# Graph layer with gathers: the source list prepared after the table of B, edge lists loaded in two row ranges, 16 gather slots

### What does this kernel compute?

```python
h = jnp.maximum(_layernorm(x, axis=-1), 0.0)
x_j, x_i = h[src], h[dst]
msg = jnp.concatenate([x_i, x_j - x_i], axis=-1)      # 64
g = jax.nn.relu(msg @ W1 + b1)                        # 64
g = jax.nn.relu(g @ W2 + b2)                          # 128
g = jax.nn.relu(g @ W3 + b3)                          # 64
m = g @ W4 + b4                                       # 32
s = jax.ops.segment_sum(m, dst, num_segments=N_NODES)
cnt = jax.ops.segment_sum(jnp.ones((m.shape[0],)), dst, num_segments=N_NODES)
out = x + s / jnp.maximum(cnt, 1.0)[:, None]
```

### What was edited?

The ring has 16 slots instead of 8 (the loop body is unrolled over the slots, so it doubles, and 15 groups instead of 7 are gathered inside prep). The two casts of `src` move from the middle of the normalisation to behind it, and its eight transposes from step 7 to step 13 of the table of B, that is behind its last pair. The edge lists load as rows 0 to 95, rows 96 to 99 and the last row, instead of rows 0 to 99 and the last row. The squares use a buffer of two chunks.

```diff
-    U = 8
+    U = 16
     GP = U - 1
     GL = (G - U) // U
...
-            sq = psb("sq", [NP, NC * D])
+            sq = psb("sq", [NP, 2, CM * D])
...
-            R0 = 7
+            R0 = PN
...
+            def squares(k):
+
+                return sq[:, k % 2, 0:(CB[k + 1] - CB[k]) * D].rearrange("p (c d) -> p c d", d=D)
...
                 def load_ids(raw, arr, s):
-                    sp.dma_start(raw[0:QP - 1, :], arr[0:(QP - 1) * RL].rearrange("(q e) -> q e", e=RL)).then_inc(s, 16)
+                    for q0, q1 in ((0, 96), (96, QP - 1)):
+                        sp.dma_start(raw[q0:q1, :], arr[q0 * RL:q1 * RL].rearrange("(q e) -> q e", e=RL)).then_inc(s, 16)
                     sp.dma_start(raw[QP - 1:QP, 0:LAST], arr[(QP - 1) * RL:E].rearrange("(q e) -> q e", q=1)).then_inc(s, 16)
...
-                    if k in (2, 3):
-                        half = slice((k - 2) * RH, (k - 1) * RH)
-                        dve.wait_ge(src_in, 32)
-                        nc.vector.tensor_copy(src_raw[:, half], src_i[:, half]).then_inc(src_fp, 1)
...
-                dve.wait_ge(dst_in, 32)
+                dve.wait_ge(src_in, 48)
+                for half in (slice(0, RH), slice(RH, RL)):
+                    nc.vector.tensor_copy(src_raw[:, half], src_i[:, half]).then_inc(src_fp, 1)
+
+                dve.wait_ge(dst_in, 48)
```

More of the change, by code:

```diff
@@ L302, in square @@
                     act.wait_ge(cen_ready, k + 1)
-                    nc.scalar.activation(cols(sq, k), cols(cen, k), ACT.Square).then_inc(sq_ready, 1)
+                    nc.scalar.activation(squares(k), cols(cen, k), ACT.Square).then_inc(sq_ready, 1)
                 def deviation(k):
@@ L435, in sum_squares @@
                     dve.wait_ge(sq_ready, k + 1)
-                    nc.vector.tensor_reduce(st[:, 2, c], cols(sq, k), AX.X, ALU.add).then_inc(ssq_ready, 1)
+                    nc.vector.tensor_reduce(st[:, 2, c], squares(k), AX.X, ALU.add).then_inc(ssq_ready, 1)
                 def normalise(k):
```

### What does the profiler show before the change?

The page is one execution under the profiler, slowest core; times in us unless marked ns, Lnnn a source line. Parts: engine busy times, 40 slices in busy tenths (PEclk is TensorE's granted clock), DMA queues, the critical chain, the costliest instruction groups (busy, mean ns, idle before and its releaser), DMA issues. The chain is left out here.

```text
span 4179.6 us, 92300 instructions
## 1 busy us (share of the span) xinstructions
PE 4060.5 (97%) x27708; PEld 2786.3 (67%) x27708; DVE 1175.2 (28%) x2541; ACT 1629.7 (39%) x4107; POOL 3080.6 (74%) x3251
## 2 busy tenths in 40 slices
PE   5799999999999999999999999999999999999998
PEld 3577766666666666666666666666666666666666
DVE  4222222222222222222222222222222222222222
ACT  3344433333333333333333333333333333333334
POOL 3577777777777777777777777777777777777775
PEclk7899999999999999999999999999999999999998
DMA  4211111111111111111111111111111111111111
GB/s 129 48 29 29 29 29 29 29 28 29 28 29 29 28 29 29 29 29 29 29 28 29 29 29 29 29 28 29 29 29 29 29 29 29 28 29 29 29 29 32
DMA packets 199355, 132.74 MB, mean 32 GB/s; under 512 B 143046, under 2 KB 145435, under 8 KB 198882
## 3 DMA queue, kind: packets, MB, share of 16 engines
q0 software_dynamic: 103136, 105.82, 13.3%
q1 hardware_dynamic: 96102, 26.65, 2.9%
q10 hardware_dynamic: 96, 0.02, 0.0%
HBM read 120.97 MB, written 9.60 MB: 31 GB/s over the span
## 5 line engine op out<-in xcount | busy, mean ns | idle before, releaser
L148 POOL DMA_INDIRECT B_g<-B_tab,idx x3223 | 3059.2, 949 | 1035.3 <-issue 988.3
L698 DVE CAST OT<-bank 96x512 bf16<-96x512 f32 x806 | 553.6, 687 | 2621.9 <-PE bank L643 2621.9
L635 PE MATMUL bank<-ident,B_g 128*64 128x128 f32 x6448 | 899.8, 284 | 39.1 <-DMA B_g<-B_tab,idx 16.7
L626 PE MATMUL bank<-h,w 64*128 64x512 f32 x1612 | 911.5, 646 | 0.0
L612 PE MATMUL bank<-w,h 128*128 128x64 f32 x6448 | 897.3, 283 | 0.0
L635 PEld LDWEIGHTS bank<-ident,B_g 128*64 128x64 f32 x6448 | 739.3, 141 | 205.3 <-DMA B_g<-B_tab,idx 178.2
L612 PEld LDWEIGHTS bank<-w,h 128*128 128x128 f32 x6448 | 786.6, 192 | 99.9 <-issue 7.7
L667 ACT ACTIVATE h<-bank,b2c 128x512 f32<-128x512 f32 x806 | 553.8, 687 | 700.7 <-PE bank L626 700.7
L657 ACT ACTIVATE h<-bank 128x256 f32<-128x256 f32 x806 | 309.0, 383 | 1095.8 <-PE bank L612 1095.8
L672 ACT ACTIVATE h<-bank 64x512 f32<-64x512 f32 x806 | 475.7, 590 | 633.0 <-PE bank L635 633.0
L643 PE MATMUL bank<-ident,O 128*96 128x128 f32 x3224 | 535.5, 290 | 14.8 <-DVE O L693 14.8
(11 more groups left out here) (75 smaller groups left out, 688.6 us busy)
## 6 DMA issues: line engine op xcount, KB each, us to landing
B_g<-B_tab,idx POOLq DMA_INDIRECT x3223
A_w<-A_tab SPq DMA_DIRECT2D x806, 12.0 KB
A_tab<-A_p SPq DMA_DIRECT2D x2, 1125.0 KB
big<-zeros SPq DMA_DIRECT2D x5, 322.3 KB
big<-in_src SPq DMA_DIRECT2D x1, 1600.0 KB
big<-in_dst SPq DMA_DIRECT2D x1, 1600.0 KB
out_dram<-o_sb SPq DMA_DIRECT2D x10, 156.2 KB
B_tab<-B_sb SPq DMA_DIRECT2D x2, 750.0 KB
```

The source lines that it names most:

```text
L148: nc.gpsimd.indirect_dma_start(out=B_g[:, u, j, :], out_offset=None, in_=B_tab[:, :], in_offset=bass.IndirectOffsetOnAxis(ap=idx[:, u, j:j ...
L626: nc.tensor.matmul(z2[b][:, :], w2[:], h1[:, b, :], start=True, stop=True).then_inc(behind_dstready, 1)
L635: last = nc.tensor.matmul(z1[b][0:H1, j * P:(j + 1) * P], B_g[:, u, j, :], ident[:], start=False, stop=(j == T - 1))
L698: nc.vector.tensor_copy(OT[:, b, :], ot_ps[0:KA, :]).then_inc(otc_ready, 1)
```

### What were the times without the change?

| | |
|---|---|
| median of 3 runs | 4176.7 us (4173.81 to 4186.05) |
| profiled execution, its span | 4179.6 us |
| TensorE busy | 4060.5 us (97%) |
| GpSimd (POOL) busy | 3080.6 us (74%), of it 3059.2 us in 3223 gathers, mean 949 ns |
| GpSimd idle ahead of gathers | 1035.3 us, of it 988.3 us "issue" |
| ScalarE busy | 1629.7 us (39%) |
| VectorE busy | 1175.2 us (28%) |
| DMA, gathers (software queue) | 103136 packets, 105.82 MB, 13.3% of 16 engines |

### Faster or slower?

Run time went down by 0.58%.

| | before | after |
|---|---|---|
| median (4 runs each) | 4175.26 us | 4150.24 us |
| lowest and highest | 4168.52 and 4186.05 us | 4148.98 and 4153.12 us |
| ratio, 95% interval | | 0.9942 (0.9925 to 0.9959) |
| profiled execution, its span | 4179.6 us | 4147.2 us |
| POOL idle ahead of gathers | 1035.3 us | 1014.5 us |

The changed kernel is faster by 25 us, 0.58%; its profiled execution is 32.4 us shorter than that of before, which lay above the median of its runs. The first view is the source view of the gathers' line after the change; it answers to the earlier trace rows and shows what ended POOL's idle time (us, times) and who waited for the gathers.

The account below looks back on a forecast made before the run. The prediction took POOL's issue of the gathers to bound the kernel: 10 us from an earlier first gather plus 10 from less idle time minus 1 for dearer gathers, 19 to 20 us, from 4176.7 to 4157 us, between 4145 and 4173.

Parts of the forecast that it names:

- POOL's issue of the gathers sets the end: Whole loop: 3190 steps of 1.25 us each, a group of four 5.0 us, and TensorE keeps up.
- The first gather: POOL's start once B_tab is written: 58 us instead of 68.42, 10 us sooner.
- The lists spread over all 16 DMA engines: Edge-list loads before the table: 96 rows use all sixteen engines, so lists and table end some 10 us sooner.
- POOL's later idle time: After the first gather: 12.90 us slot wait becomes 10.46 us of branch, then perhaps 2.5 us for a slot; saved 10.
- gathers beside other transfers: Gathers issued while other transfers run: cost 1 us more, subtracted from the saving.
- the sum of the forecast: Whole kernel: 10 for the start + 10 for idle time - 1 = 19 to 20 us saved.
- The way to the other side: TensorE starts near 148 us, not 129; if it carries the loop or POOL stalls, end 18 us later, 4195; slower 0.10.

### Why was the prediction right, and which step was mis-sized?

The prediction was 4157 us (4145 to 4173), faster; measured were 4150.24 us.

- That POOL's issue of the gathers sets the end, and TensorE keeps up, was right: after the change the gathers still follow each other at 1.25 us, and TensorE waited for them 470 times. The time went where POOL's start and its two stops (10.46 us at the branch, 12.90 us for a freed slot) went: the 33rd gather starts 31.95 us sooner and the profiled span is 32.4 us shorter.
- The first gather was put at 58 us, 10 sooner; it came at 59.37 us, 9 sooner. The lists spread over all 16 DMA engines as argued (share 1.00 and 251 GB/s, against 0.63 and 152). They were through some 4 us sooner by the windows, though, not 10, and the wait for the whole list ended no sooner on another chip: there the list was there at 27.24 us in one transfer of 100 rows and at 27.84 us with 96 and 4. What else brought the start forward is open; moving the casts behind the normalisation took away a wait of 11.18 us for the list. What the prediction did not see is that an earlier start is worth nothing without the deeper ring: with the loads and casts changed but 8 slots the kernel took 4183.99 us against 4181.67 of before on that chip. POOL then had its 28 gathers out sooner and stood 10.86 instead of 3.85 us at the block's edge.
- The step that was mis-sized is POOL's later idle time: 10 us were predicted, the trace shows 22.7. The prediction let POOL leave the first block after its 60th gather, near 133 us, and pay 10.46 us of branch and 2.5 us for the first slot again. Of the 10.46 us 8.1 were no price of the branch but a wait for SP, which came to the edge at 112.7 us after 14.19 us of issuing zeros; 2.4 us lay behind the edge. With 60 gathers ahead of the branch POOL's sequencer is itself the last there, at 120.9 us, with twelve gathers still to run. These cover the branch: POOL pauses 0.30 us. With 16 slots but only 7 groups ahead of the branch the stop came back at 12.08 us and the kernel was 6.9 us slower than one with 16 slots, 15 groups and the old loads and casts on the same chip.
- One us was charged for gathers beside other transfers; from the first gather to the last the ordinary steps took no longer on the first chip (4039.9 us of 3222 steps, against 4063.4 - 22.7 = 4040.7). On another chip the changed kernel gave back 8.2 us in them, and its gain there was 16.3 us.
- That the forecast came within 7 us is in part luck. The traces give 31.8 us for the start and the two stops, 12 us more than the sum of the forecast; the medians differ by only 25, since the profiled execution of before lay above its median, and on another chip by 16.3.
- The way to the other side, TensorE starting near 148 us, did not come: its first product ran at 124.77 us, sooner than the 129.32 us of before. The branch did not wait for the gathers that were issued, and the writes of A_tab, for which SP had waited 10.6 us behind the branch, had landed by then.

The main cause of the outcome is the ring of 16 slots: it takes POOL's two stops away, 22.7 us in the traces of the first chip. Alone it made the kernel 12.6 us faster on a second chip (ratio 0.9968, 0.9958 to 0.9978); the split loads alone nothing (0.9995, 0.9985 to 1.0004); loads and casts without the ring nothing (1.001, 1.0001 to 1.002, where the kernel before, run again, gave 1.0014 of itself). What the earlier table adds on top of the ring is not settled: 16 slots alone started their gathers at 60.29 us with the loads of before. Nor is it known why all kernels with 16 slots on the second and third chip lost part of the gain in longer gathers.

### What carries over to other kernels?

Where one engine's issue sets the end, count its stops from its first instruction to its last, and ask of each who was last: a pause at a block's edge is often a wait for another engine, here for a queue that was still issuing transfers. Work issued ahead of such an edge covers it where nothing at the edge waits for that work, as here, and a deeper ring is worth what it lets the engine issue across the edge. Making that engine start sooner is worth nothing while a later wait ends at a time that it doesn't move.

### What did the runs show of the hardware?

- POOL's sequencer ran twelve gathers ahead of their execution: it passed the end of the block, which has no drain of this engine, at 120.9 us, when the 48th of 60 had started.
- SP needed 14.19 us before, and 10.03 us after, to issue three transfers of zeros, while earlier writes were under way (DMA share 0.49 and 0.56 in these stretches); issuing held it for that long.
- The same gathers take more or less time by execution: their median was 944 ns in both traces of the first chip and with the split loads alone on the second, 946 or 947 ns in the others. On the second and third chip gathers of about 1.3 us came, mostly 14.1 or 33 us apart, while TensorE was busy without a break and not held by gathers (in the changed kernel until about 850 us, in that of before until about 500, and fewer there). In the windows, 700 to 800 us, the changed kernel and the kernel before, on the third chip:

```profile
700.00:800.00 100.00, 100.00 (x723) 70.49 (x723) 29.08 (x63) 41.65 (x106) 76.16 (x79) 1.00 0.14 28
```

```profile
700.00:800.00 100.00, 98.68 (x677) 67.04 (x676) 27.65 (x60) 39.02 (x100) 75.60 (x81) 0.98 0.14 29
```

The changed kernel issued 79 gathers in that stretch and the kernel before 81, TensorE 723 against 677 matmuls. That the long gathers come from what the other engines do in a group is only argued, and no run tried it. A busy TensorE is not enough: on the first chip, in the changed kernel, it was as busy until about 900 us, with five gathers over 1.2 us between 130 and 1000 us where the third chip had 39.
